# Six chunks with interleaved tails, centring by broadcast, and a mean gathered by GpSimd, in a graph-attention layer

**Profile.** How to read it: one execution, slowest core, us unless ns; L and a number is a source line. 1 busy time by engine, 2 the same in 40 slices (tenths; PEclk the granted TensorE clock), 3 DMA queues, 4 the chain that set the end, 5 groups by cost and what they waited for, 6 DMA issues and landing times.

```text
span 197.3 us, 2614 instructions
## 1 busy us (share of the span) xinstructions
PE 146.5 (74%) x733; PEld 82.9 (42%) x746; DVE 145.0 (74%) x578; ACT 84.9 (43%) x298; POOL 46.1 (23%) x83
## 2 busy tenths in 40 slices
PE   0268780019999999999999999999999645898000
PEld 0158770009556554464444464444463313344000
DVE  0999999868665777428969828969757686987762
ACT  2043579106930000116592107592246960575470
POOL 2399970001523222322333322320000000000000
PEclk9999998555599999999999999999999999999655
DMA  5799999999999999999999999999999999900101
GB/s 171 254 196 212 213 214 215 214 213 213 214 213 213 213 214 213 213 213 214 213 213 213 222 256 212 213 213 213 224 252 213 213 213 223 241 21 0 53 0 60
DMA packets 11090, 38.08 MB, mean 193 GB/s; under 512 B 1472, under 2 KB 1856, under 8 KB 11072
## 3 DMA queue, kind: packets, MB, share of 16 engines
q0 software_dynamic: 9216, 33.56, 85.0%
q1 hardware_dynamic: 1856, 4.33, 6.2%
HBM read 69.34 MB, written 2.10 MB: 362 GB/s over the span
## 4 chain that ended last, share of the span: by engine, by line
PE 58%; DVE 28%; ACT 8%; DMA 2%; issue 2%; DVEq 0%; ACTq 0%
PE acc L971 49%; DVE z L560 6%; PE spare L959 5%; PE Z L489 4%; DVE masks L553 3%; DVE masks L580 2%; DMA xs<-in_x_dram 2%; DVE masks L715 2%; DVE y L346 2%; DVE masks L546 2%; DVE sqH L611 2%; DVE xs L328 1%; ACT L475 1%; ACT E L448 1%; ACT y L467 1%
## 5 line engine op out<-in xcount | busy, mean ns | idle before, releaser
L971 PE MATMUL acc<-masks,split 128*128 128x512 bf16 x499 | 114.4, 383 | 8.2 <-DVE masks L715 7.4
L971 PEld LDWEIGHTS acc<-masks,split 128*128 128x128 f16 x512 | 50.2, 100 | 66.7 <-DVE masks L715 10.4
L715 DVE TENSOR_SCALAR masks<-raw,w_bf 128x1024 bf16<-128x1024 bf16 (+1 forms) x160 | 59.6, 428 | 24.9 <-PE acc L971 24.9
L503 POOL DMA_DIRECT2D raw<-in_adj_t_dram x64 | 36.9, 578 | 82.6 <-DVE masks L715 74.6
L440 ACT ACTIVATE accS<-acc,hmean 128x512 f32<-128x512 f32 (+1 forms) x10 | 5.5, 599 | 25.1 <-PE acc L971 25.1
L444 ACT ACTIVATE E<-Z,s_rden 128x128 f32<-128x128 f32 x32 | 8.8, 380 | 17.3 <-DVE s_rden L336 17.3
L448 ACT ACTIVATE E<-y 128x127 f32<-128x127 f32 x44 | 13.0, 296 | 5.7 <-DVE y L346 5.7
L959 PEld LDWEIGHTS spare<-c_gr,H 128*128 128x128 f32 x64 | 11.7, 253 | 1.7 <-issue 0.3
L950 PE MATMUL misc<-ident,masks 128*1 128x128 f32 x1 | 0.4, 372 | 14.4 <-DVE masks L677 14.4
L560 DVE TENSOR_SCALAR z<-xs,masks 128x128 f32<-128x128 f32 x32 | 10.9, 423 | 0.1
L959 PE MATMUL spare<-c_gr,H 128*128 128x1 f32 x64 | 10.6, 281 | 0.0
(11 more groups left out here) (132 smaller groups left out, 133.2 us busy)
## 6 DMA issues: line engine op xcount, KB each, us to landing
raw<-in_adj_t_dram POOLq DMA_DIRECT2D x64, 512.0 KB, 25.8
xs<-in_x_dram SPq DMA_DIRECT2D x4, 512.0 KB, 5.3
out_dram<-xs SPq DMA_DIRECT2D x3, 512.0 KB, 7.8
out_dram<-xs SPq DMA_DIRECT2D x1, 256.0 KB, 2.0
out_dram<-xs SPq DMA_DIRECT2D x2, 128.0 KB, 2.0
wa<-in_w_att_dram SPq DMA_DIRECT2D x1, 64.0 KB, 4.4
masks<-in_w_gcn_dram SPq DMA_DIRECT2D x1, 63.0 KB
masks<-in_a_dram SPq DMA_DIRECT2D x1, 0.5 KB, 4.7
```

The source lines that it names most:

```text
L503: eng.dma_start(raw[:, tile % SLOTS, :], adj_t[tile]).then_inc(raw_in[tile % SLOTS], 16)
L715: ins = eng.tensor_scalar(out=mask[:, tile % MASKS, h, j, :], in0=rawv[:, s, h, j, :], scalar1=0.0, scalar2=w_bf[:, b:b + 1], op0=ALU.is_g ...
L971: ins = nc.tensor.matmul(banks[h], part[:, b, :], m, start=(part is hi and b == 0), stop=(part is lo and b == NB - 1))
```

**Timings so far.**

| what | before |
|---|---|
| time, median of 3 runs | 199.17 us (199.0 to 200.37) |
| time of the profiled execution | 199.33 us |
| its span in the trace | 197.3 us |
| TensorE (PE) busy, share | 146.5 us, 74% |
| VectorE (DVE) busy, share | 145.0 us, 74% |
| ScalarE (ACT) busy, share | 84.9 us, 43% |
| GpSimd (POOL) busy, share | 46.1 us, 23% |
| moved by DMA | 38.08 MB, mean 193 GB/s |
| chain that ended last | PE 58%, DVE 28%, ACT 8%, DMA 2% |

**Computes.**

```python
h = jnp.maximum(_layernorm(x, axis=-1), 0.0)
# _L0_gnn_ref(h, adj, 1, W_gcn, W_att, a_att):
logx = logmap0(x, c)                      # arccosh, norm of each row
Wx = logx[:, 1:] @ W_gcn
tmp = jnp.concatenate([jnp.zeros((N, 1), x.dtype), Wx], axis=1)
fun7 = proj(expmap0(tmp, c), c)
h_in = logmap0(fun7, c)
h = h_in @ W_att
e = h @ a_att[:F_] + (h @ a_att[F_:]).T
att = jnp.where(adj > 0, e, MASK_FILL)
att = jax.nn.softmax(att, axis=1)
h_prime = att @ h
emb = jax.nn.elu(h_prime)
emb = proj(emb, c)
out = expmap0(jax.nn.sigmoid(logmap0(emb, c)), c)
x = x + out
```

**Modification.** The chunks become 8, 8, 8, 4, 2 and 2 blocks, with eight mask buffers in place of four. Each chunk has its own semaphores, and small chunks their own part of the tail's buffers, so that the stages of several tails are interleaved in one table. The sigmoid is computed as one over one plus the exponential of the negative: ScalarE does the exponential, VectorE adds one and takes the reciprocal. Centring is one subtraction for four blocks, with the mean broadcast, and the maximum with zero goes to ScalarE's copy; the squares are fused with their sums on VectorE in place of GpSimd's squares and a reduction. GpSimd starts its loads after the first part of x, multiplies all rows by their weights and halves them three times, and TensorE adds up four products in place of 32. Stores wait until the last mask is made. The part that serves inputs of a wide range, which is not entered here, is adapted and left out below.

```diff
-WIDE_B, SLIM_B = 8, 4
-WIDE_N, SLIM_N = 3, 2
-MASKS = 4
+CHUNK = [8, 8, 8, 4, 2, 2]
+PER = [TILE // (P * n) for n in CHUNK]
+COUNT = [NB // j for j in PER]
+OFFSET = [0, 0, 0, 8, 0, 2]
+ROOM = 12
+MASKS = 8
...
-WIDE_STAGES = {5: [0], 6: [1], 8: [2], 9: [3], 10: [4], 13: [5], 14: [6], 15: [7, 8]}
+WIDE_TAIL = {5: [0], 6: [1], 8: [2], 9: [3], 10: [4], 12: [5], 13: [6], 14: [7], 15: [8, 9]}
+AFTER_TILE = {(c, k): [(c - 1, stage) for stage in stages] for c in (1, 2) for k, stages in WIDE_TAIL.items()}
+AFTER_TILE |= {
+    (3, 1): [(2, 0)], (3, 2): [(2, 1)], (3, 3): [(2, 2)], (3, 4): [(2, 3), (2, 4)], (3, 6): [(2, 5)],
+    (3, 7): [(2, 6)],
+    (4, 0): [(2, 7), (3, 0), (3, 1)], (4, 1): [(2, 8), (2, 9), (3, 2)], (4, 2): [(3, 3), (3, 4)],
+    (4, 3): [(3, 5), (4, 0)],
+    (5, 0): [(4, 1), (3, 6)], (5, 1): [(4, 2), (3, 7), (4, 3), (4, 4)], (5, 2): [(3, 8), (3, 9), (4, 5)],
+    (5, 3): [(4, 6), (4, 7), (4, 8), (4, 9)] + [(5, stage) for stage in STAGES]}
...
             load_x(0)
-            load_x(1)
             eng.dma_start(wa[:, :], w_att).then_inc(att_in, 16)
             eng.dma_start(a2s[:, :], a2).then_inc(att_in, 16)
-            load_x(2)
             eng.wait_ge(zero_done, 1)
             eng.dma_start(wg[1:P, 1:P], w_gcn).then_inc(gcn_in, 16)
-            load_x(3)
...
+            for g in range(1, XG):
+                load_x(g)
+            eng.wait_ge(masked, TILES)
+            for c in range(CHUNKS):
+                eng.wait_ge(tail_dve[c], V["o1"])
+                B = slice(FIRST[c], FIRST[c] + CHUNK[c])
                 eng.dma_start(out_blocks[:, B, :], xs[:, B, :]).then_inc(stored, 16)
...
             if 5 in stages:
-                for h, blocks in enumerate(halves_of):
-                    eng.wait_ge(tail_act, ab + A[f"sig{h}"])
-                    if h == 1 or not lean:
-                        square_sums(sig, "ssq", blocks)
...
+                eng.wait_ge(ta, ab + A["ex"])
+                step(eng.tensor_scalar(out=yo, in0=yo, scalar1=1.0, scalar2=None, op0=ALU.add))
+                own("one_x")
+                step(eng.reciprocal(sigo, yo))
+                own("sig")
+                square_sums(sigo, "ssq", halves_of[1] if lean else range(n))
...
-            for h, blocks in enumerate(halves_of):
-                if lean:
-                    for b in blocks:
-                        ins = eng.activation(sig[:, b, :], y[:, b, :], ACT.Sigmoid, scale=s["f"][:, b:b + 1])
...
-            eng.preload_act_table_set("natural_log_exp_and_others")
...
+            if 5 in phases:
+                eng.wait_ge(td, vb + V["f"])
+                for b in range(n):
+                    ins = eng.activation(yo[:, b, :], yo[:, b, :], ACT.Exp, scale=s["f"][:, b:b + 1])
+                step(ins, 1 if lean else 2)
...
-            eng.wait_ge(x_in[2], 16)
-            for u in range(QN):
-                load(2 * u)
-                load(2 * u + 1)
-                B = slice(u * QB, (u + 1) * QB)
-                eng.wait_ge(z_done, u + 1)
-                eng.tensor_tensor(sqz[:, B, :], z[:, B, :], z[:, B, :], op=ALU.mult).then_inc(sqz_done, 1)
-            for tile in range(2 * QN, SLOTS):
+            eng.wait_ge(x_in[0], 16)
+            for tile in range(2):
                 load(tile)
...
+            for tile in range(2, SLOTS):
+                load(tile)
+            eng.memset(ones_col[:, :], 1.0).then_inc(ones_done, 1)
+            eng.wait_ge(gr_ready, 1)
+            eng.wait_ge(sqH_done, QN)
+            eng.tensor_tensor(weighted[:, :, :], H[:, :, :], col["gr"][:, :].to_broadcast([P, NB, D]),
+                              op=ALU.mult).then_inc(weighted_done, 1)
+            for level, left in enumerate((16, 8, 4)):
+                eng.wait_ge(weighted_done, level + 1)
+                eng.tensor_tensor(weighted[:, 0:left, :], weighted[:, 0:left, :], weighted[:, left:2 * left, :],
+                                  op=ALU.add).then_inc(weighted_done, 1)
...
-                for b in range(g * GB, (g + 1) * GB):
-                    ins = eng.tensor_scalar(out=z[:, b, :], in0=xs[:, b, :], scalar1=c["mean"][:, b:b + 1], scalar2=0.0,
-                                            op0=ALU.subtract, op1=ALU.max)
...
+                for u in (2 * g, 2 * g + 1):
+                    B = slice(u * QB, (u + 1) * QB)
+                    eng.tensor_tensor(z[:, B, :], xs[:, B, :], c["mean"][:, B].to_broadcast([P, QB, D]),
+                                      op=ALU.subtract).then_inc(z_done, 1)
...
-                step(eng.tensor_reduce(out=c["zq"][:, G], in_=sqz[:, G, 1:D], axis=AX.X, op=ALU.add))
+            for b in range(NB):
+                ins = eng.scalar_tensor_tensor(out=junk[:, b, 1:D], in0=z[:, b, 1:D], scalar=0.0, in1=z[:, b, 1:D],
+                                               op0=ALU.max, op1=ALU.mult, accum_out=c["zq"][:, b:b + 1])
...
-                if MEAN_EARLY + 2 * k < NB:
-                    mean_products(MEAN_EARLY + 2 * k, MEAN_EARLY + 2 * k + 2)
+                if k == WT // 2:
+                    eng.wait_ge(ones_done, 1)
+                    eng.wait_ge(weighted_done, 4)
+                    for q in range(4):
+                        mean = nc.tensor.matmul(spare[:, 0:1], weighted[:, q, :], ones_col[:, :], start=(q == 0),
+                                                stop=(q == 3))
+                    mean.then_inc(hsum_done, 1)
```

More of the change, by code:

```diff
@@ L30 @@
 TILE = 2048
-HT = TILE // 2
-WIDE_B, SLIM_B = 8, 4
-WIDE_N, SLIM_N = 3, 2
[L34 to L37, removed]
+CHUNK = [8, 8, 8, 4, 2, 2]
+CHUNKS = len(CHUNK)
+FIRST = [sum(CHUNK[:c]) for c in range(CHUNKS)]
+PER = [TILE // (P * n) for n in CHUNK]
+COUNT = [NB // j for j in PER]
+TILE0 = [sum(COUNT[:c]) for c in range(CHUNKS)]
+TILES = sum(COUNT)
+OFFSET = [0, 0, 0, 8, 0, 2]
+ROOM = 12
+WIDE_N = 3
+WT = 16
 SLOTS = 20
-MASKS = 4
-MEAN_EARLY = 12
-UNITS = 2 * WIDE_N + SLIM_N
+MASKS = 8
+UNITS = 8
+SLIM_B = 4
 QB = HALF // P
@@ L100, in build, with by_block @@
         masks = sb("masks", [P, MASKS, TILE], bf16)
-        mask = masks[:, :, :].rearrange("p s (h j i) -> p s h j i", h=2, j=2)
-        rawv = raw[:, :, :].rearrange("p s (h j i) -> p s h j i", h=2, j=2)
-        arena = masks[:, 2:MASKS, :].rearrange("p s n -> p (s n)").bitcast(f32)
+        def by_block(ring, slot, c):
+            return ring[:, slot, :].rearrange("p (j i) -> p j i", j=PER[c])
+        arena = masks[:, MASKS - 2:MASKS, :].rearrange("p s n -> p (s n)").bitcast(f32)
         used = [0]
@@ L143, in build @@
         gmm = sb("gmm", [1, 2], f32)
+        weighted = z
+        ones_col = sb("ones_col", [P, 1], f32)
         shift = prep(1)
@@ L146, in build @@
         wide = sb("wide", [P, 1], i32)
-        small = {n: sb("s_" + n, [P, WIDE_B], f32) for n in
+        small = {n: sb("s_" + n, [P, ROOM], f32) for n in
                  ["rden", "q", "u", "m", "w", "acosh", "ryn", "f", "ssq", "ns",
                   "ln2", "e2", "re2", "quot2", "root2", "rn", "en", "ren", "diff", "F", "hsum"]}
[L150 to L155, removed]
+        sp = sb("sp", [P, 2, ROOM], f32)
+        sp_e = sb("sp_e", [P, 2, ROOM], f32)
+        sp_r = sb("sp_r", [P, 2, ROOM], f32)
+        sp_s = sb("sp_s", [P, 2, ROOM], f32)
+        rawG = z[:, 0:8, :].rearrange("p b d -> p (b d)").bitcast(i32).rearrange("p (j i) -> p j i", j=2)
         eG = z[:, 8:16, :].rearrange("p b d -> p (b d)").rearrange("p (j i) -> p j i", j=2)
         fillG = z[:, 16:24, :].rearrange("p b d -> p (b d)")
-        mixG = sqz[:, 0:16, :].rearrange("p b d -> p (b d)")
+        mixG = masks[:, 0:2, :].rearrange("p s n -> p (s n)").bitcast(f32)
         pG = mixG[:, 0:HALF].rearrange("p (b j) -> p b j", b=SLIM_B)
@@ L225, in build @@
         lo_done = sem("lo_done")
-        tail_dve = sem("tail_dve")
-        tail_act = sem("tail_act")
-        tail_mm = sem("tail_mm")
+        tail_dve = [sem(f"tail_dve{c}") for c in range(CHUNKS)]
+        tail_act = [sem(f"tail_act{c}") for c in range(CHUNKS)]
+        tail_mm = [sem(f"tail_mm{c}") for c in range(CHUNKS)]
+        g_dve = sem("g_dve")
+        g_act = sem("g_act")
+        g_z = sem("g_z")
         g_raw = sem("g_raw")
@@ L251, in _ @@
             load_x(0)
-            load_x(1)
             eng.dma_start(wa[:, :], w_att).then_inc(att_in, 16)
             eng.dma_start(a2s[:, :], a2).then_inc(att_in, 16)
-            load_x(2)
             eng.wait_ge(zero_done, 1)
             eng.dma_start(wg[1:P, 1:P], w_gcn).then_inc(gcn_in, 16)
-            load_x(3)
-            def store(chunk, first, blocks, step="o1"):
-                eng.wait_ge(tail_dve, NV * chunk + V[step])
-                B = slice(first, first + blocks)
-                eng.dma_start(out_blocks[:, B, :], xs[:, B, :]).then_inc(stored, 16)
[L265 to L271, removed]
+            for g in range(1, XG):
[4 more added lines that the diff above has]
+                B = slice(FIRST[c], FIRST[c] + CHUNK[c])
```

(183 more changed lines are left out.)

220 lines of the change are left out of this document (86 added, 134 removed).

**After the run.** The edit cost 13.6% of the run time.

The changed kernel took 226.75 us (median of 4 runs, 225.35 to 227.4), the kernel before 199.1 us beside it: a ratio of 1.136, 95% interval 1.129 to 1.144. The profiled execution has a span of 225.4 us where before had 197.3.

The account below looks back on a forecast made before the run. VectorE was taken as the limit after the first chunk: 175 us of its work plus 28 us of idle time gave a span of 203 us, 205 us as timed, range 197 to 212.

Parts of the forecast that it names:

- The price per element: VectorE's reciprocal in the tails: 6.0 ns an element, from rows rising from 354 to 547 ns for 32 more elements.
- the 24.7 us: VectorE's added time for the sigmoid's reciprocals over 32 blocks of 128, 6.2 us of it in each wide chunk.
- Of its 52 us of idle time I keep 28: VectorE's idle time over the whole kernel: 28 of 52 us stay, for first x, last tail, last store and waits.
- The 13 us allowed for the tail with the last store: VectorE's idle time at the end: 10 us in the last tail and 3 for the last store.
- the other 15: VectorE's remaining idle time: 5 us for the first x, 10 in waits for other engines within preparation and tails.
- with 7 more it fills them, so VectorE becomes the limit after the first chunk: Wide chunks: VectorE worked 22.6 to 23.4 us in 30; 7 us more fills them, making VectorE the limit.
- VectorE's sum of 175 us: VectorE's busy time over the whole changed kernel: 145.0 us before plus added work, less centring saved, 175 us.
- a pure gain of 10.6 us for TensorE: Mean of the rows: the change takes 10.6 us of mean products off TensorE.
- The other terms of VectorE's sum: About 3 us adding one, 6 narrower masks and sixth chunk, 2 fused squares, less about 6 of 10.9 centring.
- The rival: Waits for TensorE absorb reciprocals; transfers set the last mask at about 171 us, end about 188; no separate chance given.
- ScalarE's loads of its function tables: ScalarE's table loads: the change removes them, listed among its gains with no size given.

**Why the prediction was right in direction and too small.**

The main cause of the measured outcome is that from the end of the third chunk's products to the end of the last chunk's (the last stretch) the change made VectorE the limit and gave it 23.6 us more to do (52.10 us busy against 28.48), which lengthened that stretch by 23.6 us (62.23 against 38.61). In it 11.7 us are reciprocals and 1.4 the additions of one. With the sigmoid put back on ScalarE alone the stretch took 50.33 us and the kernel 212.99 in place of 226.75 us; with five chunks in place of six alone the stretch took 51.31 and the kernel 221.05. Most of the rest lies before the first chunk's end, where GpSimd's wide operations for the mean held VectorE up: with the mean put back on TensorE alone the kernel took 220.78. With all three put back the stretch took 40.03 us and the kernel 200.13 beside 200.44 for the kernel before. So the sigmoid on VectorE is about half of the loss and the two others a little over a fifth each.

The prediction added up 175 us of work for VectorE and 28 us of idle time to a span of 203 us; the span was 225.4.

- Slower, and by VectorE's added work: right, though the reciprocals and additions that it named as the cause make only about half of the loss. The price per element, 6.0 ns read from small reciprocals, measured 6.4, and the 24.7 us became 26.5.
- The step that failed by most is "Of its 52 us of idle time I keep 28". The trace kept 41.3 (225.4 less 184.1): 11.5 before 62 us, 6.0 in the rest of the first chunk, 6.4 in the next two chunks, 10.1 in the last stretch, 7.3 in the last tail. The 13 us allowed for the tail with the last store were ample; the other 15 became 34. The prediction let 24 of 30 us of added work go into idle time; in the trace 11 of 39 did. In the second and third chunks VectorE's idle time shrank from 14.0 to 6.4 us, but in the last stretch, where it was the limit, it stayed at 10.1 us, of which 4.5 were waits for the tails' products with the attention weights and 2.1 waits for ScalarE.
- "with 7 more it fills them, so VectorE becomes the limit after the first chunk": wrong. In the second and third chunks TensorE stayed the limit (busy 29.15 of 29.34 and 29.60 of 29.93 us). With the reciprocals cut to a few elements those chunks took 29.35 and 29.41 us, so all but 0.5 of the 13.1 us of reciprocals in them were hidden. The others cost in the last stretch, where the third, fourth and fifth chunks' tails fall due between 16 tiles of masks.
- VectorE's sum of 175 us was 9 too small, for it had no term for GpSimd. GpSimd's wide operations held VectorE's up by 11.1 us, since these ended as GpSimd's ended (47.58 after 47.55, 52.17 after 52.12) and took 0.18 and 0.19 us with the mean on TensorE. I took the mean's move as a pure gain of 10.6 us for TensorE; it cost 6.0 us on balance. The Trainium skill bears on this ("SBUF — State Buffer", section "Who interferes with whom"): VectorE and GpSimd share a port pair, which is held for a whole instruction, and of two operations that both need it the later one blocks. The trace agrees, down to two reductions (0.19 and 0.17 us) that went through beside GpSimd's first operation, a kind that by that section never contends on this chip.
- Together the 9 us of work and the 13 us of waits make the 22 us by which the span of 203 fell short. The other terms of VectorE's sum came out 2 us too high together.
- The rival, an end at 188 us because the waits for TensorE absorb the reciprocals, came true only for the second and third chunks. Its gain from a short last chunk is real, since with five chunks the last tail took 21.24 in place of 15.98 us; but the two small chunks cost 10.9 us in the stretch before.
- ScalarE's loads of its function tables (1.28 us each) were counted as a gain when they went. What replaced them cost more: with them back in exchange for the addition and the reciprocal the last tail took 15.36 us, in the changed kernel 15.98.

**What to carry to other kernels.**

Price added work in the stretch where it falls due: the same reciprocal was all but free under TensorE's products and cost nearly its full length some 30 us later (12.6 us less work there took 11.6 us off the stretch), where one engine made both the masks and the tails. A sum of busy time gives that engine's work, not the span; what it waits for has to be added stage by stage. Before work is moved to GpSimd, look at what VectorE does in those microseconds, and cut a last chunk smaller only if the added small operations have an idle engine to run on: here the last tail gained 5.3 us and the stretch before it lost 10.9.

**What the runs showed of the hardware.**

- VectorE's reciprocal took 6553, 3353 and 1752 ns for 1024, 512 and 256 elements a partition, 6.25 ns for each further one, where an addition of one on 1024 elements took 694 ns.
- A VectorE operation of 32 elements took 4.31 us beside a GpSimd operation of 7.06 us, and 0.18 us without it; two reductions of 32 elements that began beside that GpSimd operation kept their usual times (0.19 and 0.17 us).
- The masks' time falls less than their width: 64 masks of 256 columns were 13.2 us busy, 32 of 512 columns, with the same elements in all, 8.9.
- TensorE slowed down after waiting. After 7.13 us of idle time eight products of 512 columns took 3.59 us, and with the reciprocal cut to one element of each block, with 0.78 us of idle time ahead, the same eight took 1.90; the granted clock of the last stretch was 0.86 there and 0.97 in that run, a mix of its two levels, 1.2 and 2.4 GHz. The last sixteen products of 256 columns, after 3.69 us of idle time, took 3.29 us where sixteen before them took 1.92. On the chain that ended last these two are together 3.1 us longer than at the faster pace, so a part of the loss was paid in TensorE's speed; how much of it is due to the reciprocals no run took by itself. Timeline of TensorE, the changed kernel and then the run with the short reciprocals:

```profile
170.24 3.59 PE L995 MATMUL acc<-masks,split 128*128 128x512 bf16 x8 [7.13 <-DVE masks L763]
206.09 3.29 PE L995 MATMUL acc<-masks,split 128*128 128x256 bf16 x16 [3.69 <-DVE masks L763]
...
162.42 1.90 PE L995 MATMUL acc<-masks,split 128*128 128x512 bf16 x8 [0.78 <-DVE masks L763]
```
